# Layer 1's k, v and first q projected block by block inside the second seam

## The edit

Inside the seam, PE multiplies each block of 128 tokens by the first k, v and q weights as soon as that block's low part is written; k and v go to the two slots, q to banks 0 and 1. The attention stage finds them there. The weights come by DMA at the start of the feed-forward stage, and POOL splits them ahead of its seam steps. The feed-forward's last four additions into `acc` stand in seam steps 0 to 3 in place of 4 to 7. In the list `start`, the first score block now stands ahead of the second q.

```diff
-    start = [("K", 0), ("VT", 0), ("Q", 0), ("V", 0), ("V", 1), ("Q", 1)] if one else []
-    start += [("S", u, b) for u in range(AHEAD) for b in (3, 2, 1, 0)]
+    start = [("K", 0), ("VT", 0), ("Q", 0)]
+    MADE = len(start)
+    start += [("V", 0), ("V", 1), ("S", 0, 3), ("Q", 1)] + [("S", u, b) for u in range(AHEAD) for b in (3, 2, 1, 0) if (u, b) != (0, 3)]
...
@@ attention, scalar (vector has the low parts alike)
+                    elif it == ("Q", 0):
+                        act.wait_ge(slot_full, full(g, n))
+                        for h in range(2):
+                            act.activation(qh[:, 0, h * HALF:(h + 1) * HALF], core.banks[h][:, :], ACT.Copy,
+                                           scale=-DH1 ** -0.5).then_inc(q_first_hi, 1)
...
@@ attention, tensor
-                for it in first:
+                for it in first[MADE:]:
                     item(0, place_start, it)
...
@@ swiglu, sync
                 sp.sem_inc(S["raw_loaded0"], LOADS)
+                for to, src in ahead:
+                    sp.dma_start(to, src).then_inc(ahead_loaded, 16)
                 turns(sp, body)
                 for b in range(way.RING):
                     way.load(sp, b)
-                for to, src in ahead:
-                    sp.dma_start(to, src).then_inc(ahead_loaded, 16)
                 way.sync(sp)
...
@@ swiglu, gpsimd
                 turns(pool, body)
+                pool.wait_ge(ahead_loaded, 16 * len(ahead))
+                splits = ((projected["wkv_raw"][:, :, :], projected["wkvh"][:, :, :], projected["wkvl"][:, :, :]),
+                          (projected["wq_raw"][:, 0, :, :], projected["wqh"][:, 0, :, :], projected["wql"][:, 0, :, :]))
+                for n, (raw_w, hi, lo) in enumerate(splits):
+                    pool.tensor_copy(hi, raw_w).then_inc(next_hi, 1)
+                    pool.wait_ge(next_hi, n + 1)
+                    pool.tensor_tensor(lo, raw_w, hi.bitcast(F32), ALU.subtract).then_inc(next_lo, 1)
                 for b in range(TB):
                     way.gpsimd(pool, b)
...
@@ swiglu, vector
                 for s in range(Seam.STEPS):
-                    if TB // 2 <= s < TB:
-                        add(FT - 1, s)
+                    if s < TB // 2:
+                        add(FT - 1, TB // 2 + s)
                     way.vector(dve, s)
...
@@ swiglu, tensor
+                def project(b):
+
+                    toks = slice(b * P, (b + 1) * P)
+                    wkvh, wkvl, wqh, wql = (projected[n] for n in ("wkvh", "wkvl", "wqh", "wql"))
+                    pe.wait_ge(way.lo, b + 1)
+                    if b == 0:
+                        pe.wait_ge(next_lo, 2)
+                        pe.wait_ge(S["added"], ADDED + TB)
+                    outs = (core.slots[0][:, toks], core.slots[1][:, toks], core.banks[b // 4][:, b % 4 * P:(b % 4 + 1) * P])
+                    for out, hi, lo in zip(outs, (wkvh[:, :, 0:P], wkvh[:, :, P:2 * P], wqh[:, 0, :, :]),
+                                           (wkvl[:, :, 0:P], wkvl[:, :, P:2 * P], wql[:, 0, :, :])):
+                        products(pe, out, [pr for k in range(KT) for pr in three(hi[:, k, :], lo[:, k, :], xh[:, k, toks], xl[:, k, toks])])
+
                 for b in range(TB):
                     way.tensor(pe, b)
+                    if b >= 2:
+                        project(b - 2)
+                project(TB - 2)
+                project(TB - 1)
```

More of the change, by code:

```diff
@@ L873, in attention @@
     place_last = {it: n for n, it in enumerate(schedule(False))}
-    HI0 = sum(it[0] in ("K", "Q", "V") for it in start)
+    HI0 = sum(it[0] in ("K", "Q", "V") and it != ("Q", 0) for it in start)
     with core.stage(name) as sb:
@@ L891, in attention @@
             wq_raw, wkv_raw = io["wq_raw"], io["wkv_raw"]
-            wqh, wql = sb("wqh", [P, 2, KT, P], F32R), sb("wql", [P, 2, KT, P], F32R)
+            wqh, wql, wkvh, wkvl = (io[n] for n in ("wqh", "wql", "wkvh", "wkvl"))
             vt = sb("vt", [P, T])
-            wkvh, wkvl = sb("wkvh", [P, KT, 2 * P], F32R), sb("wkvl", [P, KT, 2 * P], F32R)
         else:
@@ L916, in attention @@
         hi_done = core.sem(f"{name}_hi_done")
+        q_first_hi = core.sem(f"{name}_q_first_hi")
         slot_free = core.sem(f"{name}_slot_free")
@@ L1035, in _ @@
             def _(pool):
-                pool.sem_inc(kv_split, 1)
-                pool.sem_inc(q_split, 2)
+                pool.sem_inc(kv_split, 1 + 1)
+                pool.sem_inc(q_split, 2 + 1)
+                pool.sem_inc(w_hi, 2)
                 pool.sem_inc(wo_split, 2 if one else 1)
@@ L1131, in _ @@
                     for n, (what, j) in enumerate(W_FIRST):
-                        prepare(0, what, j, n + 1, place_start)
+                        if n >= 2:
+                            prepare(0, what, j, n + 1, place_start)
                     for u in range(3):
@@ L1249, in item @@
                                           vh[:, part, :].rearrange("p b n -> p (b n)").bitcast(F32), ALU.subtract).then_inc(slot_free, 1)
+                    elif it == ("Q", 0):
+                        dve.wait_ge(q_first_hi, 2)
+                        for h in range(2):
+                            cols = slice(h * HALF, (h + 1) * HALF)
+                            lo = dve.scalar_tensor_tensor(ql[:, 0, cols], core.banks[h][:, :], -DH1 ** -0.5,
+                                                          qh[:, 0, cols].bitcast(F32), ALU.mult, ALU.subtract)
+                        lo.then_inc(slot_free, 1)
                     elif it[0] == "Q":
@@ L1312, in _ @@
                     item(0, place_start, it, his)
-                    his += it[0] in ("K", "Q", "V")
+                    his += it[0] in ("K", "Q", "V") and it != ("Q", 0)
                 for u in range(NORM_AHEAD):
@@ L1322, in _ @@
                 pe.sem_inc(pv_done, 4)
-                pe.sem_inc(slot_full, N)
+                pe.sem_inc(slot_full, N + MADE)
                 def project(out, hi, lo):
@@ L1749, in _, with swiglu @@
                         select_first(b - 3)
-def swiglu(core, consts, acc, xh, xl, tables, io, x_src, x_dst, ahead):
+def swiglu(core, consts, acc, xh, xl, tables, io, x_src, x_dst, ahead, projected):
     nc = core.nc
@@ L1791, in swiglu @@
         ahead_loaded = core.sem("f0_ahead_loaded")
+        next_hi, next_lo = core.sem("f0_next_hi"), core.sem("f0_next_lo")
         way = Seam(core, "s2", consts, x_src, x_dst, lambda b: acc[:, b, :], lambda eng, b: eng.wait_ge(S["added"], ADDED + b + 1),
@@ L2400, in program @@
             wkv_raw = right(nc.sbuf_tensor("wkv_raw", [P, KT, 2 * P], F32, side="right"))
+            wkvh, wkvl = (right(nc.sbuf_tensor(n, [P, KT, 2 * P], F32R, side="right")) for n in ("wkvh", "wkvl"))
+            wqh, wql = (right(nc.sbuf_tensor(n, [P, 2, KT, P], F32R, side="right")) for n in ("wqh", "wql"))
+            projected = {"wkv_raw": wkv_raw, "wq_raw": wq_raw, "wkvh": wkvh, "wkvl": wkvl, "wqh": wqh, "wql": wql}
             ahead = [(wkv_raw[:, :, i * P:(i + 1) * P], io[f"L1_attn_w_{w}"].rearrange("(k p) n -> p k n", p=P)[:, :, 0:P])
@@ L2404, in program @@
                       for j in range(2)]
-            swiglu(core, consts, acc, xh, xl, tables, fed, x_scr[0], x_scr[1], ahead)
+            swiglu(core, consts, acc, xh, xl, tables, fed, x_scr[0], x_scr[1], ahead, projected)
         last = {"at_h": sb("at_h", [P, 2, T], F32R), "at_l": sb("at_l", [P, 2, T], F32R),
@@ L2410, in program @@
                   {"wq": io["L1_attn_w_q"], "wk": io["L1_attn_w_k"], "wv": io["L1_attn_w_v"], "wo": io["L1_attn_w_o"],
-                   "wq_raw": wq_raw, "wkv_raw": wkv_raw, "ahead": loads, **last})
+                   **projected, "ahead": loads, **last})
         ctx_w.close()
```

## The program it belongs to

```python
x = x + _layernorm(_L0_ffn_ref(_layernorm(x, axis=-1), ...), axis=-1)
x = x + _layernorm(_L1_attn_ref(_layernorm(x, axis=-1), w_q, w_k, w_v, w_o), axis=-1)
# _L1_attn_ref: 32 heads of 128 in 8 groups of 4, one k and one v for each group
q = (hidden_states @ w_q).reshape(B, S, Hkv, g, D)
k = (hidden_states @ w_k).reshape(B, S, Hkv, D)
v = (hidden_states @ w_v).reshape(B, S, Hkv, D)
scores = where(causal, einsum('bqhgd,bkhd->bhgqk', q, k) * scale, -inf)
probs = softmax(scores); attn = einsum('bhgqk,bkhd->bqhgd', probs, v); return attn @ w_o
```

## Baseline

| what | us |
|---|---|
| median of 3 runs (lowest, highest) | 1808.19 (1807.58, 1809.75) |
| the profiled execution, its span | 1804.6, 1802.9 |
| PE busy over the span | 1641.5 (91%) |
| PE busy in 640 to 660 us, granted clock | 4.46 of 20, clock 0.50 |
| PE busy in 660 to 670 us, granted clock | 9.04 of 10, clock 0.75 |
| PE busy in 670 to 680 us, granted clock | 10.00 of 10, clock 1.00 |
| POOL's first `normalise` of layer 1 starts | 699.35 |
| last xl of the seam on DVE starts, takes | 655.36, 0.69 |
| one 128x512 matmul to the next, before and after 665 us | 0.43, 0.23 |
| second Q: first matmul, first op after it (scores) | 682.83, 688.53 |
| second minimum of scores on DVE starts | 692.75 |
| feed-forward's start: wait of PE for its second weight selection | 3.00 (until 426.56) |

### Its profile

One profiled execution on the slowest core, in us unless ns is written; L12 is line 12 of the kernel. 1 busy time (PEld: TensorE's weight loads), 2 busy tenths in 40 slices (PEclk: granted clock), 3 DMA queues, 4 the chain that ended last, 5 costly groups with the idle time before them and its releaser, 6 DMA issues. The chain is left out here.

```text
span 1802.9 us, 28195 instructions
## 1 busy us (share of the span) xinstructions
PE 1641.5 (91%) x8886; PEld 1302.9 (72%) x8886; DVE 1047.7 (58%) x2355; ACT 804.3 (45%) x1811; POOL 664.5 (37%) x649
## 2 busy tenths in 40 slices
PE   6599999867999847999999999999999999999876
PEld 5455565456888636888888888888878888888765
DVE  5477777294665564545645646546555455555584
ACT  4157777643222224534544444444444354345443
POOL 4313121343333223533542542533433444344342
PEclk9789999988999969999999999999999999999988
DMA  4822120022112030001000000010010000000011
GB/s 142 146 40 39 21 31 9 24 84 83 35 53 60 17 102 30 25 7 30 23 6 29 23 12 23 23 35 6 21 31 6 23 29 12 17 12 13 1 47 47
DMA packets 72543, 63.74 MB, mean 35 GB/s; under 512 B 7203, under 2 KB 54177, under 8 KB 72460
## 3 DMA queue, kind: packets, MB, share of 16 engines
q1 hardware_dynamic: 72478, 62.93, 13.6%
HBM read 50.80 MB, written 11.69 MB: 35 GB/s over the span
## 5 line engine op out<-in xcount | busy, mean ns | idle before, releaser
L1079 POOL TENSOR_TENSOR a_probs<-a_probs,a_rinv 128x128 f32<-128x128 f32 (+7 forms) x256 | 285.6, 1147 | 598.2 <-DVE a_rinv L1271 598.2
L1288 DVE TENSOR_TENSOR a_pt_l<-bank,a_pt_h 128x256 fp32r<-128x256 f32 (+1 forms) x448 | 220.0, 499 | 387.9 <-ACT a_pt_h L1190 381.8
L1190 ACT ACTIVATE a_pt_h<-bank 128x256 fp32r<-128x256 f32 (+1 forms) x448 | 199.2, 445 | 538.3 <-PE bank L1428 537.1
L1232 DVE CUSTOM_DVE_ANT_0 a_probs<-slot,mask 128x1024 f32<-128x1024 f32 (+7 forms) x256 | 192.0, 753 | 57.5 <-PE slot L223 54.1
L1428 PE MATMUL bank<-ident,a_probs 128*128 128x128 f32 x1152 | 205.2, 278 | 15.6 <-DVE a_pt_l L1288 8.4
L727 DVE CUSTOM_DVE_ANT_0 a_junk<-slot,mask 128x128 f32<-128x128 f32 (+7 forms) x256 | 181.1, 752 | 65.0 <-PE slot L751 63.8
L1153 ACT ACTIVATE a_probs<-a_probs,a_low 128x1024 f32<-128x1024 f32 (+7 forms) x256 | 197.8, 777 | 19.2 <-DVE a_low L1232 15.9
L711 ACT ACTIVATE a_pt<-bank 128x512 f32<-128x512 f32 (+3 forms) x384 | 161.4, 499 | 57.2 <-PE bank L778 54.4
L1428 PEld LDWEIGHTS bank<-ident,a_probs 128*128 128x128 f32 x1152 | 142.9, 141 | 56.2 <-DVE a_pt_l L1288 23.5
L223 PE MATMUL bank<-a_pt_h,a_vh 128*128 128x256 f32 (+1 forms) x448 | 178.4, 398 | 0.0
L223 PE MATMUL slot<-a_kh,a_qh 128*128 128x512 f32 (+3 forms) x384 | 133.7, 348 | 12.8 <-DVE a_vt L1244 5.5
(11 more groups left out here) (309 smaller groups left out, 3616.8 us busy)
## 6 DMA issues: line engine op xcount, KB each, us to landing
wq_raw<-in_L_attn_w_q SPq DMA_DIRECT2D x32, 256.0 KB, 5.9
a_wo_raw<-in_L_attn_w_o SPq DMA_DIRECT2D x32, 256.0 KB
f_raw<-in_L_ffn_qweight_gu SPq DMA_DIRECT2D x80, 64.0 KB, 2.2
a_q_stack<-q_parts SPq DMA_DIRECT2D x30, 128.0 KB
f_raw<-in_L_ffn_qweight_down SPq DMA_DIRECT2D x10, 256.0 KB, 3.6
q_first<-q_parts SPq DMA_DIRECT2D x18, 128.0 KB, 9.0
acc<-in_L_attn_resid SPq DMA_DIRECT2D x8, 256.0 KB, 5.3
q_parts<-p_rh SPq DMA_DIRECT2D x8, 256.0 KB, 2.3
```

The lines of the kernel that those rows point to most:

```text
L1079: pool.tensor_tensor(block_of(u, b), block_of(u, b), rinv[:, u % NB, b:b + 1].to_broadcast([P, width(u, b)]), ALU.mult).then_inc(norm_done, 1)
L1190: act.activation(pt_h[:, n % 4, c:HALF], tbank[n % 2][:, c:HALF], ACT.Copy).then_inc(pt_hi, 1)
L1232: dve.tensor_tensor_reduce(block_of(u, b), slot_of(n)[:, 0:w], mask[:, T - w:T], 1.0, 3e38, ALU.add, ALU.min, low[:, i, b:b + 1]).then_inc ...
L1288: dve.tensor_tensor(pt_l[:, n % 4, c:HALF], tbank[n % 2][:, c:HALF], pt_h[:, n % 4, c:HALF].bitcast(F32), ALU.subtract).then_inc(pt_lo, 1)
```

## On the chip

The kernel now needs 1.9% more time.

| | median, us (lowest, highest) | runs |
|---|---|---|
| before | 1808.07 (1807.58, 1809.75) | 4 |
| with the change | 1844.17 (1843.69, 1844.27) | 4 |

The ratio is 1.0192, with a 95% interval of 1.0180 to 1.0204: the change makes the kernel 36 us slower. The profiled executions have spans of 1802.9 and 1842.0 us, 39.1 apart. That is more than the medians differ, as the profiled one of before (1804.6 us) lies 3.5 us under its median.

A forecast was written before the change was run, and what follows sets the result against it. PE was to become the seam's bound, ending only 4 us earlier; the reciprocal after the barrier would come 4.4 us later and the early DMAs add about 1.8: +6.2 us, giving 1814 us, range 1808 to 1820.

The forecast's parts named there:

- the first block, half of it at the low clock, takes 6 us; five steps of 4.5 and two blocks of 4.1 follow: In the seam, after the third transposes near 638.8 us: PE's block projections and transposes, ending near 675.5, only 4 us earlier.
- narrow products are dear even at full clock: PE in the seam: 0.114 us per narrow matmul, 36 per block 4.1 us, some 4.5 with transposes, above a 3.1 to 4.2 step.
- The part behind the barrier: Attention start: DVE's clearing and copies, once hidden by projections, put the reciprocal 28 us after PE's last projection, 4.4 us later.
- The early DMAs: Feed-forward start: four large DMAs ahead of the nibbles DVE awaits, with PE behind it, cost about 1.8 us more.
- The strongest way to the other side: Full clock from first block, seam ends near 671, better overlap, early DMAs free: about 1804 us; faster by over 0.2%: chance 0.09.

## Review

### Why the prediction missed: the clock of a narrow stream

The main cause of the 36 us is TensorE's clock. The change turns 72 projections of 512 columns, which ran after the seam, into 288 of 128 columns inside it. PE enters them at half clock (0.50, 1.2 GHz), with one group of transposes of 1.1 us in every 3.7 us of the seam ahead of them. It stays there until the last one, 65 us later, although it is busy without a gap. With 16 wide matmuls put ahead of the first block and nothing else changed, the clock was 1.00 in every later window of the stream and the kernel took 1818.86 us in place of 1844.17: 25.3 us back, net of the 5.4 us that the extra matmuls cost.

Point by point:

- Forecast: slower, 1814 us, 1808 to 1820. The direction held; the time was 30 us above it and outside the range. The direction owes nothing to the slow clock: with the clock brought up ahead of the first block, the time less the extra matmuls is some 1813.5 us (an estimate, 1818.86 less 5.4), still above the kernel before.
- The step that failed: "the first block, half of it at the low clock, takes 6 us; five steps of 4.5 and two blocks of 4.1 follow". It took for granted that the clock rises inside the first block, as it did some 4 us into the 512-column projections of the kernel before. The 0.114 us for each narrow matmul came from a place in the mixture where the clock was up already (1.00 from 1739.5 to 1741 us). At half clock they started every 0.213 us, and the stretch from the third transposes to the last product took 65.9 us in place of some 38. With all narrow products in one run behind the seam, 61 us long, the clock stayed at 0.50 as well (1854.63 us); by pieces of 256 columns, equally many per us at half clock, it rose after 3.5 us (1815.33 us).
- The Trainium skill, "TensorE: Matmul & The Clock Gate", in the part "What's actually happening", says that activity releases the throttle and that it is a matter of time and not of how many matmuls, with a 128-column stream among its examples. By that rule the narrow stream would have come up and the time would have been near the forecast. For the 256- and 512-column streams the traces agree (up after 3.5 and some 3 us); for 128-column float32r products, each with its own weights, 61 and 65 us at 0.50 speak against it, and the measurement decides.
- That narrow products are dear even at full clock was right. Once up, one started every 0.11 us, and 288 took 32 us (668.32 to 700.31), where 72 wide ones took 18.2, the slow start among them. At half clock the spacing halved from 512 columns to 256 (0.427 to 0.213 us), but stayed 0.213 from 256 to 128, so the columns alone didn't set it there. The Trainium skill, "TensorE: Matmul & The Clock Gate", in the part "Back-to-back issue gap", says that in a stream of weight loads and matmuls both set the spacing; for 128 columns the traces agree.
- The part behind the barrier was sized well: 28 us from PE's last product to the reciprocal that releases layer 1's loop were forecast against 19.4 before, and 29.7 against 19.6 were measured. Its steps came near too: v's transposes 8.6 us behind the last product (8 forecast), the first scores 11.1 (10.3), the second q 13.8 (13). Of it, clearing `acc` (3.47 us) was tried alone, on the kernel with 512-column projections: put off until after the reciprocal, it shortened that stretch from 29.5 to 25.5 us; the ratio to before went from 1.0035 to 1.0011, with intervals that touch. The rest is read from the timeline: before the change those copies ran behind PE's projections, now PE waits 8.17 us for the copy of v.
- The early DMAs: 1.8 us were forecast. DVE's wait for the nibbles grew by 2.8 us (9.80 to 12.59) and PE's by 2.7. In all seven traces of kernels with the early DMAs DVE's wait was 12.3 to 13.4 us, against 9.80 in the one trace of before; no kernel put these DMAs back, so the cause is argued from the traces. A further 2.0 us of the traces' difference lie ahead of the changed code, and seven traces with the same code there spread over 3.1 us.
- The strongest way to the other side had the clock full from the first block and about 1804 us. With the clock up from the first block on, the kernel still took 1818.86 us, some 1813.5 without the extra matmuls by the estimate above, so the full clock alone doesn't lead there. Nothing here turned the change into a gain: with 512-column projections behind the seam and `acc` cleared later it was within 0.3% of the kernel before.

### What to carry to other kernels

Before a block of work is cut into narrow matmuls and laid into a stretch where TensorE is mostly idle, price it at half clock from end to end as well, and not only for its first microseconds: a duration read elsewhere in the profile holds only if the clock was the same there. If narrow pieces are needed, either make them wider (here the clock rose with 256 columns, which cost as much per matmul as 128 at half clock and hardly more at full) or see to it that the clock is up when they begin. And work that is hidden behind a dense stretch of another engine comes back onto the path when that stretch is moved ahead of a barrier.

### What the runs showed of the hardware

- A gapless stream of 128-column float32r matmuls, each with its own 128x128 weights, stayed at a granted clock of 0.50 for 61 us, and in the change for 65. The same stream entered at 1.00 stayed at 1.00 for 32 us, and with four transposes between blocks for 34. In these four kernels it kept the level at which it was entered.
- PE was busy 10.00 of 10 us at either clock, so its busy time doesn't tell them apart; the granted clock does, and so does the count of 128-column matmuls in the window (48 to 50 at half clock, 92 or 93 at full).
- At half clock 128 and 256 columns start every 0.213 us, so the second half of the columns is free; at full clock it is 0.11 against 0.11 to 0.12.
- Why 288 matmuls of 128 columns left the clock down, where 144 of 256 columns over the same tokens brought it up, these runs don't settle.
